# Zero matmuls ahead of the look-ups, three early one-hots on ScalarE, and the last tile's first layer in two part sums

**Profile.** The page is one execution under the profiler, slowest core; times in us unless marked ns, Lnnn a source line. Parts: engine busy times, 40 slices in busy tenths (PEclk is TensorE's granted clock), DMA queues, the critical chain, the costliest instruction groups (busy, mean ns, idle before and its releaser), DMA issues.

```text
span 646.1 us, 16918 instructions
## 1 busy us (share of the span) xinstructions
PE 625.0 (97%) x7686; PEld 169.8 (26%) x7686; DVE 530.4 (82%) x518; ACT 140.1 (22%) x164; POOL 432.4 (67%) x452
## 2 busy tenths in 40 slices
PE   4899999999999999999999988999999999999998
PEld 1333333323232222222222211222222222222233
DVE  6998999999989788988888857789887888889800
ACT  1066786576820000000000000000100000010011
POOL 4777777777777777777777777777777777750000
PEclk9899999999999999999999978999999999999999
DMA  8932222000104010001010100001000110000000
GB/s 230 327 74 49 48 48 47 15 15 14 16 15 160 16 16 14 15 14 15 14 15 15 15 15 14 15 14 15 14 16 14 17 15 14 15 12 3 1 1 0
DMA packets 24216, 22.70 MB, mean 35 GB/s; under 512 B 8320, under 2 KB 22544, under 8 KB 24016
## 3 DMA queue, kind: packets, MB, share of 16 engines
q0 software_dynamic: 14336, 7.37, 7.7%
q1 hardware_dynamic: 9392, 13.76, 7.0%
q10 hardware_dynamic: 416, 0.49, 0.4%
HBM read 21.58 MB, written 0.01 MB: 33 GB/s over the span
## 4 chain that ended last, share of the span: by engine, by line
POOL 55%; PE 25%; issue 17%; DMA 1%; DVE 0%; ACT 0%; ACTq 0%; POOLq 0%
POOL rows L531 37%; POOL rows L518 18%; PE z_ps L744 8%; PE t_ps L723 6%; PE aux_ps L769 4%; PE t_ps L783 3%; PE t_ps L728 2%; PE aux_ps L778 1%; PE t_ps L787 1%; DMA ids_all<-in_ids 1%; DMA rows<-in_tables,row_of 0%; DVE prod L643 0%; PE aux_ps L793 0%; ACT h L607 0%; ACTq L540 0%
## 5 line engine op out<-in xcount | busy, mean ns | idle before, releaser
L531 POOL DMA_INDIRECT rows<-in_tables,row_of x336 | 318.7, 949 | 102.4 <-issue 102.4
L643 DVE TENSOR_TENSOR prod<-t_ps,et_odd 128x1024 f32<-128x1024 f32 x180 | 208.5, 1201 | 33.7 <-PE t_ps L723 26.5
L643 DVE TENSOR_TENSOR prod<-t_ps,et_even 128x1024 f32<-128x1024 f32 x180 | 207.8, 1199 | 31.1 <-PE t_ps L723 27.0
L744 PE MATMUL z_ps<-prod,pick_sb 128*32 128x512 f32 x1560 | 214.5, 609 | 0.0
L518 POOL DMA_INDIRECT rows<-in_tbl,ids_all x112 | 113.5, 1013 | 41.0 <-issue 33.8
L723 PE MATMUL t_ps<-et_hot,w 32*64 32x512 f32 x1408 | 103.9, 621 | 3.2 <-DVE et_even L653 2.4
L744 PEld LDWEIGHTS z_ps<-prod,pick_sb 128*32 128x32 f32 x1560 | 31.7, 108 | 164.9 <-DVE prod L643 99.8
L769 PE MATMUL aux_ps<-z_even,w 128*32 128x512 f32 (+1 forms) x480 | 58.5, 507 | 0.0
L697 PE MATMUL aux_ps<-onehot,numbers_raw 128*32 128x512 bf16 x392 | 45.3, 394 | 11.4 <-DVE onehot L629 11.4
L629 DVE TENSOR_SCALAR onehot<-ids,numbers_raw 128x2048 bf16<-128x2048 int16 (+1 forms) x82 | 55.3, 718 | 0.3 <-DMA ids<-in_hot_ids 0.3
L552 ACT ACTIVATE onehot<-ids,numbers_raw 128x1024 bf16<-128x1024 int16 x44 | 50.1, 1139 | 19.6 <-PE aux_ps L697 18.2
(11 more groups left out here) (45 smaller groups left out, 281.5 us busy)
## 6 DMA issues: line engine op xcount, KB each, us to landing
ids<-in_hot_ids SPq DMA_DIRECT2D x12, 512.0 KB, 9.1
rows<-in_tables,row_of POOLq DMA_INDIRECT x336
rows<-in_tbl,ids_all POOLq DMA_INDIRECT x112
w<-in_w SPq DMA_DIRECT2D x1, 1792.0 KB
w<-in_pairs SPq DMA_DIRECT2D x2, 576.0 KB, 9.4
w<-in_pairs SPq DMA_DIRECT2D x2, 448.0 KB
numbers_raw<-in_hot SPq DMA_DIRECT2D x1, 640.0 KB, 11.0
w<-in_pairs SPq DMA_DIRECT2D x2, 320.0 KB, 7.7
```

The costliest lines, as they stand in the source:

```text
L531: nc.gpsimd.indirect_dma_start(rows[:, q % ROW_SLOTS, b, first:first + DIM], None, x["tables"], bass.IndirectOffsetOnAxis(ap=row_of[:, c - ...
L643: nc.vector.tensor_tensor(prod[:, g % PROD_SLOTS, 2 * half:2 * half + size, :], ps[:, 0:size, :], et(n, right).unsqueeze(1).to_broadcast([ ...
L744: last = nc.tensor.matmul(z_ps[col * DIM:(col + 1) * DIM, :], pick[:, slot, :], prod[:, g % PROD_SLOTS, u, :], start=(g == column[0]), sto ...
```

**Timings so far.**

- median time, 3 runs: 647.99 us (647.89 to 648.76)
- profiled execution: time, span: 647.97 us, 646.1 us
- busy PE, DVE, POOL, ACT over the span: 625.0, 530.4, 432.4, 140.1 us
- chain that ended last: POOL 55%, issue 17%, PE 25%; it leaves POOL at 475 us
- PE busy, granted clock, 16 to 24 us: 6.89 of 8.00 us, 0.79
- PE busy, granted clock, 300 to 400 us: 95.81 of 100.00 us, 0.97
- PE busy, granted clock, 400 to 500 us: 99.85 of 100.00 us, 0.98
- PE busy, granted clock, 500 to 620 us: 120.00 of 120.00 us, 1.00
- first L783 matmul, first L787 matmul, end: 616.29, 635.61, 646.1 us
- L783 weight loads x42: start 0.43 us apart

**Task.**

```python
e = jnp.stack([tbl_f[ids[:, f]] for f in range(40)], axis=1)   # 2048 x 40 x 32
z = einsum('bke,kef,bkf->bk', e[:, I, :], W, e[:, J, :])       # 780 pairs of fields, each with its 32x32 matrix
h = jnp.concatenate([z, dense_ctx], axis=1)                    # 796 columns
h = jnp.maximum(h @ W_top1 + b_top1, 0.0)                      # 512
h = jnp.maximum(h @ W_top2 + b_top2, 0.0)                      # 256
y = h @ W_top3                                                 # 1
```

**Modification.** Six things are edited.

- VectorE clears a 128x512 bf16 area first; TensorE multiplies it 16 times ahead of the first look-up, and 6 times between the look-ups of chunk 0 and chunk 1 of the first tile. The results go to a bank that is overwritten.
- ScalarE makes one one-hot matrix for each hot chunk of the first tile, which VectorE made before.
- The hot groups of tile 3 (4 groups) move from the loop of tile 3 into that of tile 2; the places of the turns of tiles 2 and 3 move with it (TURN_AT, NEXT_TURN_AT).
- The last tile's first layer is summed in two parts. Passes 0 to 3 of all four blocks m stand beside the groups of tile 3 ("part"), and ScalarE writes each partial sum with its bias to h1. Passes 4 to 6 are summed apart: block 0 with passes 4 and 5 beside the last groups, the others after the last group.
- VectorE adds the second part to the first and takes the maximum with zero, where ScalarE did one activation.
- In the loop of tile 3 the layers go one pass to a group, and two to each third group, unsplit.

```diff
+ZEROS_FIRST, ZEROS_BETWEEN = 16, 6
...
 def later_tile(n):
-    return COLD_GROUPS if n < TILES - 1 else COLD_GROUPS[:Z_SLOTS] + HOT_GROUPS + COLD_GROUPS[Z_SLOTS:]
+    blocks = [(n, of) for of in COLD_GROUPS]
+    if n < TILES - 2 or n == TILES - 1:
+        return blocks
+    return blocks[:Z_SLOTS] + [(n + 1, of) for of in HOT_GROUPS] + blocks[Z_SLOTS:]
...
+EARLY_ON_ACT = [((0, 5),), ((1, 4),), ((2, 5),)]
 def on_act(n, c, k):
+    if n == 0:
+        return any((c, k) in some for some in EARLY_ON_ACT)
...
-TURN_AT = {n: {5: 6, 6: 12, 7: 17, 8: 25, 9: 33} if n < TILES - 1 else {5: 9, 6: 15, 7: 22, 8: 29, 9: 37}
-           for n in range(1, TILES)}
-NEXT_TURN_AT = {3: 41, 4: 45}
+TURN_AT = {1: {5: 6, 6: 12, 7: 17, 8: 25, 9: 33}, 2: {5: 9, 6: 15, 7: 22, 8: 29, 9: 37},
+           3: {4: 2, 5: 6, 6: 12, 7: 18, 8: 26, 9: 34}}
+NEXT_TURN_AT = {1: {3: 41, 4: 45}, 2: {3: 44}}
...
+PART = 4
+LAST_BESIDE = {40: [("hid1", TILES - 1, 0, (PART, None))],
+               42: [("hid1", TILES - 1, 0, (PART + 1, 0))], 43: [("hid1", TILES - 1, 0, (PART + 1, 1))]}
...
-            yield next(layers, []) + ([("block", *turns[k], 0)] if k in turns else [])
+            if n < TILES - 1:
+                layers = next(spread)
+            else:
+                layers = next(spread, []) if k == 0 else sum((next(together, []) for _ in range(1 + (k % 3 == 0))), [])
+                layers = layers + LAST_BESIDE.get(k, [])
+            yield layers + ([("block", *turns[k], 0)] if k in turns else [])
...
+            act.wait_ge(first_loaded[0], 16)
+            early_matrices(0)
...
+                elif kind == "part":
+                    act.wait_ge(aux_filled, FILLS[kind, n, c])
+                    nc.scalar.activation(h1[:, c, :], aux_ps[:, :], ACT.Identity,
+                                         bias=b1[:, c:c + 1]).then_inc(aux_taken, 1)
...
+            nc.vector.memset(zeros, 0.0).then_inc(zeros_made, 1)
...
+            for m in range(HID1 // P):
+                dve.wait_ge(aux_filled, len(FILLS) + m)
...
+                nc.vector.tensor_tensor(h1[:, m, :], second, h1[:, m, :], ALU.add).then_inc(h1_summed, 1)
+                dve.wait_ge(h1_summed, m + 1)
+                nc.vector.tensor_scalar(h1[:, m, :], h1[:, m, :], 0.0, None, ALU.max).then_inc(h1_made, 1)
...
+            def multiply_zeros(many):
+                for _ in range(many):
+                    nc.tensor.matmul(t_ps[T_SLOTS - 1][:, 1, :], zeros[:, 0:P], zeros, start=True, stop=True)
...
+            pe.wait_ge(zeros_made, 1)
+            multiply_zeros(ZEROS_FIRST)
...
-            for t in range(Z_BLOCKS - 1):
-                last_hid1(1, t)
+            for m in range(1, HID1 // P):
+                for t in range(PART, Z_BLOCKS - 1):
+                    last_hid1(m, t)
             layer("hid1", TILES - 1, 0, Z_BLOCKS - 1, None)
-            last_hid1(1, Z_BLOCKS - 1).then_inc(aux_filled, 1)
-            for m in range(2, HID1 // P):
-                for t in range(Z_BLOCKS):
-                    last = last_hid1(m, t)
-                last.then_inc(aux_filled, 1)
+            for m in range(1, HID1 // P):
+                last_hid1(m, Z_BLOCKS - 1).then_inc(aux_filled, 1)
             for t in range(HID1 // P):
-                pe.wait_ge(aux_taken, len(JOBS) + t)
+                pe.wait_ge(h1_made, t + 1)
```

More of the change, by code:

```diff
@@ L122, in work @@
     for n in range(1, TILES):
-        for of in later_tile(n):
-            group(n, of)
+        for tile, of in later_tile(n):
+            group(tile, of)
             plan.extend(next(steps))
@@ L168, in beside_first_tile @@
     return steps
+EARLY_ON_ACT = [((0, 5),), ((1, 4),), ((2, 5),)]
 def on_act(n, c, k):
+    if n == 0:
+        return any((c, k) in some for some in EARLY_ON_ACT)
     few = {(1, 1): (2, 6), (1, 2): (2, 6)}
     return k in (few.get((n, c), ()) if n < 2 else (1, 4, 7))
-TURN_AT = {n: {5: 6, 6: 12, 7: 17, 8: 25, 9: 33} if n < TILES - 1 else {5: 9, 6: 15, 7: 22, 8: 29, 9: 37}
-           for n in range(1, TILES)}
-NEXT_TURN_AT = {3: 41, 4: 45}
+TURN_AT = {1: {5: 6, 6: 12, 7: 17, 8: 25, 9: 33}, 2: {5: 9, 6: 15, 7: 22, 8: 29, 9: 37},
+           3: {4: 2, 5: 6, 6: 12, 7: 18, 8: 26, 9: 34}}
+NEXT_TURN_AT = {1: {3: 41, 4: 45}, 2: {3: 44}}
 WHOLE_PASSES = 3
+PART = 4
+LAST_BESIDE = {40: [("hid1", TILES - 1, 0, (PART, None))],
+               42: [("hid1", TILES - 1, 0, (PART + 1, 0))], 43: [("hid1", TILES - 1, 0, (PART + 1, 1))]}
 def passes():
-    for n in range(TILES):
+    for n in range(TILES - 1):
         for kind, parts, sums in (("hid1", HID1 // P, Z_BLOCKS), ("hid2", HID2 // P, HID1 // P)):
@@ L191, in passes, with spread_passes @@
                 for t in range(sums):
-                    if n == TILES - 1 and t == Z_BLOCKS - 1:
-                        return
                     yield kind, n, m, t, 0 < t < sums - 1
         yield "out", n, 0, 0, False
-def spread_passes():
+    for m in range(HID1 // P):
+        for t in range(PART):
+            yield "part", TILES - 1, m, t, False
+def spread_passes(left, split):
     whole = 0
-    for kind, n, m, t, can_split in passes():
+    for kind, n, m, t, can_split in left:
         if kind == "out":
             yield [(kind, n, m, (x, None)) for x in range(HID2 // P)]
-        elif whole >= WHOLE_PASSES and can_split:
+        elif split and whole >= WHOLE_PASSES and can_split:
             yield [(kind, n, m, (t, 0))]
@@ L213, in beside_later_tiles @@
 def beside_later_tiles():
-    layers = spread_passes()
+    left = passes()
+    spread, together = spread_passes(left, True), spread_passes(left, False)
     for n in range(1, TILES):
@@ L218, in beside_later_tiles @@
         if n + 1 < TILES:
-            turns |= {k: (n + 1, c) for c, k in NEXT_TURN_AT.items()}
+            turns |= {k: (n + 1, c) for c, k in NEXT_TURN_AT[n].items()}
         for k, _ in enumerate(later_tile(n)):
-            yield next(layers, []) + ([("block", *turns[k], 0)] if k in turns else [])
+            if n < TILES - 1:
[4 more added lines that the diff above has]
+            yield layers + ([("block", *turns[k], 0)] if k in turns else [])
 PLAN, GROUPS = work()
@@ L231, in ends_job @@
         return k == ROW_BLOCKS[c] - 1
-    sums = {"hid1": Z_BLOCKS, "hid2": HID1 // P, "out": HID2 // P}
+    sums = {"part": PART, "hid1": Z_BLOCKS, "hid2": HID1 // P, "out": HID2 // P}
     return kind == "turn" or (kind in sums and k in ((sums[kind] - 1, None), (sums[kind] - 1, 1)))
@@ L237 @@
 JOB = {job: x for x, job in enumerate(JOBS)}
+TAKEN_BY_ACT = len(JOBS) - 1
 BLOCK_TURN = {(n, c): x for x, (n, c) in enumerate((n, c) for kind, n, c, _ in PLAN if kind == "block")}
@@ L394, in dlrm_tower_kernel @@
         gathered = [sem(f"gathered{r}") for r in range(ROW_SLOTS)]
+        zeros_made = sem("zeros_made")
         rest_made = sem("rest_made")
@@ L406, in dlrm_tower_kernel @@
         aux_taken = sem("aux_taken")
+        h1_summed = sem("h1_summed")
+        h1_made = sem("h1_made")
         y_stored = sem("y_stored")
@@ L411, in dlrm_tower_kernel @@
         GATHERS = 16 * PER * BT
+        zeros = prod[:, 0, 0, :].bitcast(BF16)[:, 0:TB]
         def et(n, c):
@@ L495, in _ @@
             for n in range(TILES):
-                sp.wait_ge(aux_taken, (JOB["out", n, 0] if n < TILES - 1 else len(JOBS) + 5) + 1)
+                sp.wait_ge(aux_taken, (JOB["out", n, 0] if n < TILES - 1 else TAKEN_BY_ACT + HID2 // P) + 1)
                 sp.dma_start(out_v[n], y[0:P:DIM, :]).then_inc(y_stored, 16)
@@ L549, in compare @@
                     act.wait_ge(ids16_loaded[u % IDS_SLOTS], 16 * (u // IDS_SLOTS + 1))
-                    act.wait_ge(onehot_used, j - ONEHOT_SLOTS + 1)
+                    if j >= ONEHOT_SLOTS:
+                        act.wait_ge(onehot_used, j - ONEHOT_SLOTS + 1)
                 to = onehot[:, j % ONEHOT_SLOTS, fields, :]
@@ L555, in compare, with early_matrices @@
                 nc.scalar.activation(to, to, ACT.Relu, bias=1.0, scale=-1.0).then_inc(onehot_made_act, 1)
+            def early_matrices(part):
+                for c, k in EARLY_ON_ACT[part]:
+                    for half in range(2):
+                        compare(HOT_STEP[0, c, k], half)
             def take_z(n, b, g):
@@ L569, in _ @@
                     for half in range(2):
-                        if j - half < len(HOT_STEPS) and ON_ACT[j - half]:
+                        if j - half < len(HOT_STEPS) and ON_ACT[j - half] and HOT_STEPS[j - half][0] > 0:
                             compare(j - half, half)
@@ L574, in _ @@
                         take_z(*Z_LAST[n], n)
-                elif kind in ("t", "block") or not ends_job(kind, n, c, k):
+                elif kind in ("t", "block") or not ends_job(kind, n, c, k) or (kind, n) == ("hid1", TILES - 1):
                     continue
@@ L579, in _ @@
                     nc.scalar.activation(et(n, c), aux_ps[:, :], ACT.Copy).then_inc(aux_taken, 1)
+                    if n == 0 and c + 1 < len(EARLY_ON_ACT):
```

(33 more changed lines are left out.)

**Predicted.** The prediction took TensorE to bound the kernel from 34 us on, save where GpSimd's gathers come late. Start about 0, middle -7.5 and end +4 on 648 gave about 644.3 us, range 640.0 to 647.6 us 8 times in 10.

**After the run.** New time over old: 0.9929, so faster.

The changed kernel takes 643.8 us (median of 4 runs, 642.76 to 644.6) where the kernel before takes 648.32 us (median of 4 runs, 647.89 to 648.76): ratio 0.9929, 95% interval 0.991 to 0.9949, so 0.7% faster. The profiled execution has a span of 642.7 us; before it was 646.1 us.

The account below looks back on a forecast made before the run.

Parts of the forecast that it names:

- The middle: Tiles 2 and 3: later turns remove both idle times and the half-clock stretches after them, 7.5 us less.
- both idle times: TensorE's waits of 2.35 and 1.84 us in the middle, claimed to be removed by later turns.
- the half clock after them: Middle: slow-clock stretches after the idle times, granted clock 0.97 and 0.98 over 100 us each, some 2.5 us won.
- a wait at 475 us: Middle: a wait near where GpSimd leaves the chain of waits, claimed to give a little of the 7.5 us.
- The end: Tile 3 and tail: twelve passes leave the tail, 10.3 us, but cost 11.8 us beside groups; 4 us more in sum.
- 4 us for the last groups: Last ten groups, without passes: TensorE idles 3 us over seven groups, and 1 us more while VectorE drains.
- The start: First look-ups: 1 to 2 us earlier, but TensorE already waits for the first gathered chunk; worth about 0.
- The total: Whole kernel: 648 - 7.5 + 4, about 644.3 us; faster by over 0.2% had chance 0.74.
- The way to slower: Last ten groups: short idles lower TensorE's clock; with half the middle's gain, about 651 us; slower had chance 0.11.

**Why the prediction was right.**

**The main cause.** The change is faster because four groups of the last tile now stand in tile 2's loop, so that the turns of gathered chunks come some groups later and the rows are there. (It is the third edit of the list; the title does not name it.) GpSimd issues the gathers at a pace that none of these edits moves: one takes 0.95 us and 0.30 us of issue, 20 us for a chunk's sixteen, and over its 336 gathers of the later tiles GpSimd waited for nothing longer than 0.3 us. The first line is from the page of the kernel before; the second is its list of waits, with the total, the number and the longest:

```profile
L531 POOL DMA_INDIRECT rows<-in_tables,row_of x336 | 318.7, 949 | 102.4 <-issue 102.4
POOL rows L531 <- issue: 102.4, 336, 0.3
```

The kernel before asked for the rows too early, stood idle and then ran part of the way at half clock. The proof is in three numbers. The kernel before with one gather of sixteen left out took 636.1 us against 649.4 us, and tile 2's stage (from 343.2 us to 481.6 us, up to the point where tile 2's last block of z is taken) fell from 138.4 to 126.5 us. The same edit left the changed kernel at its ratio (0.9926 and 0.9929 of the kernel before). And the moved groups with their turns, alone, gave 0.9924. No run put the turns later without moving the groups, so how much of this the new places alone would bring stays open.

**The middle.** The prediction took 7.5 us off for both idle times, the half clock after them and a little for a wait at 475 us. The mechanism was right and the size too small: tile 2's 46 own groups took 12.1 us less. The term that was mis-sized was the clock. A granted clock of 0.97 over 100 us and of 0.98 over another 100 us is 3 + 2 = 5 us of lost TensorE time; the prediction wrote "some 2.5 us". The share is already the loss and must not be halved again. The stage cut at the takings of z blocks says the same; these are the two stretches of the kernel before in which the waits lie:

```profile
365.17:393.47 28.30, 25.95 (x282) 5.75 (x278) 18.97 (x18) 1.28 (x3) 21.48 (x23) 0.88 0.10 15
393.47:420.34 26.87, 25.03 (x264) 5.55 (x256) 19.35 (x18) 1.28 (x3) 20.17 (x23) 0.94 0.09 14
```

With the sixteenth gather left out these stretches took 22.02 and 22.37 us, together 10.8 us less. Idle time is 4.2 us of that, the granted clock 0.12 x 28.30 + 0.06 x 26.87 = 5.0 us, and 1.6 us are in neither. The stage's last stretch (464.22 to 481.57 us), which holds VectorE's wait at 477 us, took 1.2 us less. The Trainium skill, in "TensorE: Matmul & The Clock Gate", section "HAM oscillation — how this bites in real kernels", describes waits for a DMA that drop TensorE to half rate, at a cost of the throttled time x (1 - 1.2/2.4). This trace agrees in kind: behind the first wait the granted clock was 0.50 from 381 to 385 us, the stage with the waits had 0.96 over 138.4 us, and 1.00 once the gathers came early enough.

**The end.** The prediction said that taking twelve passes out of the tail does not pay, since TensorE has nothing free beside the groups: 10.3 us saved, 4 us more in sum. The sign was right, the sum was too small. The tail gave 10.2 us, tile 3's groups cost 17.2 us more, and so the part sums cost 6.9 us where no gather interferes. The missing term was the PSUM bank that all dense-layer sums share. With two passes beside one group, the end of a sum and the start of the next meet, and TensorE waits 0.81 us for ScalarE, four times, and 0.40 us once: 3.6 us. No profiled kernel with at most one pass beside a group shows such a wait there. In turn the prediction's 4 us for the last groups, where VectorE is the slower engine, were somewhat too many. From the distances between starts an estimate is 3 us: the last eight groups took 19.49 us (599.29 to 618.78 us) where eight of 1.92 us and the passes beside them make 17.4 us, and the last products' sums end 0.7 us later than before. With the front part in both kernels and the four groups unmoved in both, adding the part sums took the kernel from 648.5 to 653.4 us.

**Why the part sums may not be a plain loss.** With the moved groups alone, tile 3 runs into its own gathers and loses 8.8 us (132.45 us for 46 groups that can run in 123.7 us). With the part sums the passes fill that time and no turn waits, for 6.9 us: by the two traces 1.9 us better. On one chip, the changed kernel without zeros and early one-hots took 643.3 us, the moved groups alone 644.2 us; the intervals of the two ratios overlap (0.9891 to 0.9926 and 0.9907 to 0.9941), so that the part sums win anything is not shown. The prediction added the stages up and did not see this; the plain sum of a 12 us gain would have been 636 us.

**The start.** The prediction gave the zeros and the early one-hots a value of about 0, as the first gathered chunk ends the next wait anyway. This held: the look-ups end 1 us earlier and then wait 2.64 us instead of 0.87 us. In the profiled execution the start even cost 1.7 us, since the clock fell behind that wait. Not every execution pays this: of the four runs of the changed kernel two had a mean granted clock of 0.997 and took 644.5 and 644.6 us, and two had 1.000 and took 643.1 and 642.8 us. On the kernel before, the front part alone gave a ratio of 0.9983 (0.997 to 0.9996), a gain of 0.2% where the delay makes the waits for gathers shorter. Where all gathers came early enough, the first stage took 345.4 us with the front part (changed kernel) and 342.5 us without (kernel before), 3 us more. Taken out of the changed kernel it moved the median from 643.8 to 643.3 us on different chips, which does not settle its sign there.

**The total.** The predicted gain was 3.5 us, from -7.5 and +4, which gives 644.5 us; the prediction wrote 644.3 us. The spans differ by 3.4 us, from -12.1, +6.9 and +1.7. The total was met by luck: the errors of the middle and the end are of like size and opposite sign, and the total is no proof of the terms.

**The way to slower.** The prediction feared that short idle times in the last ten groups would drop the clock. They did not: the granted clock was 1.00 from 590 to 623 us, and 1.00 over the whole of tile 3's stage with 4.3 us of idle time in it, none longer than 0.81 us (the 3.6 us of hand-overs, and 0.7 us at its first pass, for ScalarE's taking of the last z block).

**What to carry to other kernels.**

Before moving work off a tail, ask where it goes: beside work that already fills the engine it costs its full price, and a shared accumulator bank adds a hand-over for each pair of sums that meet. Where transfers arrive at a fixed pace, the places at which they are asked for are worth as much as the work itself, and removing a few of the transfers shows in one run what their waits cost. Add stages up only after looking at the next arrival: a gain in one stage can become a wait in the next, and a loss can be swallowed there.

**What the runs showed of the hardware.**

- TensorE's turn of the first gathered chunk began between 33.96 and 35.23 us in all eight profiled kernels, with the zeros and early one-hots or without. In seven of them TensorE waited for its rows, and the work ahead of it had ended between 32.05 and 33.22 us; in the changed kernel without the front part the work ahead ran up to it (34.87 us).
- A wait of 2.5 to 2.7 us at that point was followed by a half-clock stretch in three profiled kernels (granted clock 0.89 over 32 to 48 us) and not in a fourth, where it stayed 1.00 after a wait of 2.53 us. The lines are of the same stretch in the changed kernel and in the one with the groups unmoved:

```profile
32.00:48.00 16.00, 13.36 (x193) 4.54 (x186) 12.51 (x14) 8.89 (x9) 12.44 (x12) 0.89 0.25 63
```

```profile
32.00:48.00 16.00, 13.47 (x218) 4.73 (x206) 13.81 (x16) 9.69 (x10) 12.34 (x13) 1.00 0.31 76
```

  So 0.11 x 16 = 1.8 us at this place come and go with the same instructions ahead of it. The four runs of the changed kernel show it too: a mean granted clock of 0.997 twice and of 1.000 twice, 1.6 us apart in time. In the kernel before, a half-clock stretch lay at 16 to 32 us (granted clock 0.89), ahead of the gather, for which TensorE still waited 0.87 us.
- TensorE was busy 97% of the span in the kernel before, in the changed kernel, and in the kernel before with fewer gathers, whose times differ by up to 13 us. The Trainium skill, in "Perfetto Trace Analysis", section "Identifying the Most-Contended Engine", says that the busy share of matmuls is no good measure of how close a kernel is to roofline. The traces agree that it says little; idle times and the granted clock by stage told what the share did not.
